# The combining stage of a routed layer: marks from a ratio of probabilities, all on VectorE, sequences in pairs

### What is the reference?

```python
def _collect(eo_b, ei_b, pos_b, tk_b):
    out = eo_b[ei_b, pos_b]
    return jnp.sum(tk_b[..., None] * out, axis=1)

def _layernorm(x, axis=-1, eps=1e-05):
    m = jnp.mean(x, axis=axis, keepdims=True)
    v = jnp.var(x, axis=axis, keepdims=True)
    return (x - m) / jnp.sqrt(v + eps)

y = jax.vmap(_collect)(expert_outputs, indices, positions, top_k_probs)
x = _layernorm(x + y)
```

### Which lines change?

The first and the second probability are no longer both written into the mark matrix: VectorE computes their ratio once for all tokens, the matrix holds 1 at the first slot and the ratio at the second, and the first probability is applied as a factor when the residual is added, one instruction for each sequence instead of one for four. The matrix takes two VectorE instructions for a sequence, the second of which compares and adds; GpSimd keeps the power only. Turning, copying and gathering go by pairs of sequences, with a copy of 1024 columns over two PSUM banks. Some rings become three deep.

```diff
--- before.py
+++ after.py
@@ -1347,73 +1347,71 @@
 
 def build_combine(core, given, slot_read, prob, iota256):
     nc = core.nc
-    TURN_BANK, Y_BANK, X_BANK = 0, 2, 4
+    TURN_BANK, Y_BANK, X_BANK = 0, 4, 6
+    PAIRS = B // 2
     with Stage(core, "combine") as st:
-        c1 = st.sb("c1", [T, 4, SLOTS])
+        inv = st.sb("inv", [T, B])
+        ratio = st.sb("ratio", [T, B])
         c2 = st.sb("c2", [T, 4, SLOTS])
         cw = st.sb("cw", [T, 4, SLOTS])
-        both = st.sb("both", [128, 4, 4, 128])
+        both = st.sb("both", [128, 3, 2, 4, 128])
         z = st.sb("z", [T, 3, GB, C])
         stats = st.sb("stats", [T, 2, GB, 6])
-        mv = st.sb("mv", [T, 2, GB, 2])
+        mv = st.sb("mv", [T, 3, GB, 2])
         ve = st.sb("ve", [T, 2, GB])
-        rstd = st.sb("rstd", [T, 2, GB])
-        offset = st.sb("offset", [T, 2, GB])
-        first_here = st.sem("first_here")
-        first_marked, second_marked, cw_ready, turned, both_done, y_ready, z_done = (st.sem(n) for n in (
-            "first_marked", "second_marked", "cw_ready", "turned", "both_done", "y_ready", "z_done"))
+        rstd = st.sb("rstd", [T, 3, GB])
+        offset = st.sb("offset", [T, 3, GB])
+        inverted, ratio_done, marked, cw_ready, turned, both_done, y_ready, z_done = (st.sem(n) for n in (
+            "inverted", "ratio_done", "marked", "cw_ready", "turned", "both_done", "y_ready", "z_done"))
         stat_done, mv_done, ve_done, rstd_done, offset_done, x_done, x_turned, xT_done = (st.sem(n) for n in (
             "stat_done", "mv_done", "ve_done", "rstd_done", "offset_done", "x_done", "x_turned", "xT_done"))
-        STEPS = B + 12
+        STEPS = PAIRS + 7
 
         def group_at(t, lag):
 
-            n, r = divmod(t - lag, GB)
+            n, r = divmod(t - lag, 2)
             return n if r == 0 and 0 <= n < NG else None
+
+        def pair_bank(p):
+            return TURN_BANK + 2 * (p % 2)
 
         with nc.Block() as block:
             @block.gpsimd
             def _(pool):
                 st.clear_retired(pool)
-
-                def mark_first(b):
-
-                    if b >= 4:
-                        pool.wait_ge(cw_ready, b - 3)
-                    nc.gpsimd.tensor_scalar(c1[:, b % 4, :], iota256[:, :], slot_read[:, b, 0:1], prob[:, b, 0:1], ALU.is_equal,
-                                            ALU.mult).then_inc(first_marked, 1)
-
-                def rsqrt(n):
+                for n in range(NG):
                     pool.wait_ge(ve_done, n + 1)
-                    nc.gpsimd.tensor_tensor(rstd[:, n % 2, :], ve[:, n % 2, :], core.pow_half[:, :], ALU.pow).then_inc(rstd_done, 1)
-
-                for t in range(STEPS):
-                    if t < B and t % 3 != 2:
-                        mark_first(t)
-                    n = group_at(t, 8)
-                    if n is not None:
-                        rsqrt(n)
+                    if n >= 3:
+                        pool.wait_ge(x_done, GB * (n - 2))
+                    nc.gpsimd.tensor_tensor(rstd[:, n % 3, :], ve[:, n % 2, :], core.pow_half[:, :], ALU.pow).then_inc(rstd_done, 1)
 
             @block.tensor
             def _(pe):
-                def turn(b):
-                    pe.wait_ge(cw_ready, b + 1)
-                    if b >= 2:
-                        pe.wait_ge(both_done, b - 1)
-                    for s in range(2):
-                        nc.tensor.transpose(core.psum[:, TURN_BANK + b % 2, s * 128:(s + 1) * 128], cw[:, b % 4, s * 128:(s + 1) * 128], core.ident[:, :])
-                    for s in range(2):
-                        mm = nc.tensor.transpose(core.psum[:, TURN_BANK + b % 2, (2 + s) * 128:(3 + s) * 128], given[:, b, 8 * s:8 * s + 8, :].rearrange("p e s -> p (e s)"), core.ident[:, :])
+                def turn(p):
+                    if p >= 2:
+                        pe.wait_ge(both_done, p - 1)
+                    for k in range(2):
+                        for s in range(2):
+                            nc.tensor.transpose(core.psum[:, pair_bank(p) + k, (2 + s) * 128:(3 + s) * 128],
+                                                given[:, 2 * p + k, 8 * s:8 * s + 8, :].rearrange("p e s -> p (e s)"), core.ident[:, :])
+                    for k in range(2):
+                        b = 2 * p + k
+                        pe.wait_ge(cw_ready, b + 1)
+                        for s in range(2):
+                            mm = nc.tensor.transpose(core.psum[:, pair_bank(p) + k, s * 128:(s + 1) * 128], cw[:, b % 4, s * 128:(s + 1) * 128],
+                                                     core.ident[:, :])
                     mm.then_inc(turned, 1)
 
-                def gather(b):
-                    n, j = b // GB, b % GB
-                    pe.wait_ge(both_done, b + 1)
-                    if j == 0 and n >= 2:
-                        pe.wait_ge(z_done, n - 1)
-                    for s in range(2):
-                        mm = nc.tensor.matmul(core.psum[:, Y_BANK + n % 2, j * C:(j + 1) * C], both[:, b % 4, s, :], both[:, b % 4, 2 + s, :],
-                                              start=(s == 0), stop=(s == 1))
+                def gather(p):
+                    n, h = p // 2, p % 2
+                    pe.wait_ge(both_done, p + 1)
+                    if h == 0 and n >= 2:
+                        pe.wait_ge(z_done, GB * (n - 1))
+                    for k in range(2):
+                        j = 2 * h + k
+                        for s in range(2):
+                            mm = nc.tensor.matmul(core.psum[:, Y_BANK + n % 2, j * C:(j + 1) * C], both[:, p % 3, k, s, :], both[:, p % 3, k, 2 + s, :],
+                                                  start=(s == 0), stop=(s == 1))
                     mm.then_inc(y_ready, 1)
 
                 def turn_x(n):
@@ -1425,28 +1423,28 @@
                     mm.then_inc(x_turned, 1)
 
                 for t in range(STEPS):
-                    if t < B:
+                    if t < PAIRS:
                         turn(t)
-                    if 0 <= t - 2 < B:
-                        gather(t - 2)
-                    n = group_at(t, 11)
+                    if 0 <= t - 1 < PAIRS:
+                        gather(t - 1)
+                    n = group_at(t, 6)
                     if n is not None:
                         turn_x(n)
 
             @block.scalar
             def _(act):
-                def copy_both(b):
-                    act.wait_ge(turned, b + 1)
-                    if b >= 4:
-                        act.wait_ge(y_ready, b - 3)
-                    nc.scalar.activation(both[:, b % 4, :, :], core.psum[:, TURN_BANK + b % 2, :].rearrange("p (s t) -> p s t", s=4),
+                def copy_both(p):
+                    act.wait_ge(turned, p + 1)
+                    if p >= 3:
+                        act.wait_ge(y_ready, p - 2)
+                    nc.scalar.activation(both[:, p % 3, :, :, :], core.psum[:, pair_bank(p):pair_bank(p) + 2, :].rearrange("p k (s t) -> p k s t", s=4),
                                          ACT.Identity).then_inc(both_done, 1)
 
                 def normalise(n):
                     act.wait_ge(offset_done, n + 1)
                     for j in range(GB):
-                        nc.scalar.activation(core.x[:, n * GB + j, :], z[:, n % 3, j, :], ACT.Identity, bias=offset[:, n % 2, j:j + 1],
-                                             scale=rstd[:, n % 2, j:j + 1]).then_inc(x_done, 1)
+                        nc.scalar.activation(core.x[:, n * GB + j, :], z[:, n % 3, j, :], ACT.Identity, bias=offset[:, n % 3, j:j + 1],
+                                             scale=rstd[:, n % 3, j:j + 1]).then_inc(x_done, 1)
 
                 def copy_xT(n):
                     act.wait_ge(x_turned, n + 1)
@@ -1454,78 +1452,85 @@
                                          ACT.Identity).then_inc(xT_done, 1)
 
                 for t in range(STEPS):
-                    if t < B:
+                    if t < PAIRS:
                         copy_both(t)
-                    n = group_at(t, 9)
+                    n = group_at(t, 5)
                     if n is not None:
                         normalise(n)
-                    n = group_at(t, 11)
+                    n = group_at(t, 6)
                     if n is not None:
                         copy_xT(n)
 
             @block.vector
             def _(dve):
                 def mark_second(b):
-                    if b % 3 == 2:
-                        nc.vector.tensor_scalar(c1[:, b % 4, :], iota256[:, :], slot_read[:, b, 0:1], prob[:, b, 0:1], ALU.is_equal,
-                                                ALU.mult).then_inc(first_here, 1)
-                    nc.vector.tensor_scalar(c2[:, b % 4, :], iota256[:, :], slot_read[:, b, 1:2], prob[:, b, 1:2], ALU.is_equal,
-                                            ALU.mult).then_inc(second_marked, 1)
-
-                def weights(b):
-                    if b % 3 == 2:
```

(65 more changed lines are left out.)

### What does the profiler show before the change?

One profiled execution on the slowest core, in us unless ns is written; L12 is line 12 of the kernel. 1 busy time (PEld: TensorE's weight loads), 2 busy tenths in 40 slices (PEclk: granted clock), 3 DMA queues, 4 the chain that ended last, 5 costly groups with the idle time before them and its releaser, 6 DMA issues. The chain is left out here.

```text
span 1305.4 us, 27643 instructions
## 1 busy us (share of the span) xinstructions
PE 1122.6 (86%) x10294; PEld 883.3 (68%) x10295; DVE 971.7 (74%) x2377; ACT 867.9 (66%) x1652; POOL 544.8 (42%) x601
## 2 busy tenths in 40 slices
PE   7649999984786699999969999999999847888886
PEld 3327777774335477777768888888988735666664
DVE  5947777653857589999936777777777838999996
ACT  5627888851345578888835666666676627888885
POOL 3956767620027323333320111011111166999994
PEclk9958999985889799999979999999999959999999
DMA  4000000002000200000010000000000000000000
GB/s 109 1 7 2 2 3 2 2 3 49 1 1 1 57 2 2 2 2 2 2 32 1 1 2 1 2 1 2 2 1 2 1 3 1 10 11 9 18 10 17
DMA packets 23255, 12.20 MB, mean 9 GB/s; under 512 B 8906, under 2 KB 22806, under 8 KB 23126
## 3 DMA queue, kind: packets, MB, share of 16 engines
q1 hardware_dynamic: 22550, 10.44, 3.3%
q10 hardware_dynamic: 576, 0.00, 0.0%
HBM read 8.34 MB, written 2.10 MB: 8 GB/s over the span
## 5 line engine op out<-in xcount | busy, mean ns | idle before, releaser
L1613 POOL TENSOR_TENSOR xattn_rstd<-xattn_ve,pow_half 128x1 f32<-128x1 f32 x32 | 17.6, 550 | 333.6 <-DVE xattn_ve L1852 333.6
L1815 DVE TENSOR_REDUCE xattn_negmax<-psum 128x4 f32<-128x308 f32 x128 | 61.2, 478 | 92.9 <-PE psum L1688 92.9
L1756 ACT ACTIVATE xattn_uv<-psum 128x616 f32<-128x616 f32 x124 | 84.8, 684 | 41.4 <-PE psum L1665 41.4
L1761 ACT ACTIVATE xattn_sc<-xattn_sc 128x308 f32<-128x308 f32 x128 | 58.9, 460 | 64.3 <-DVE xattn_sc L1822 60.7
L698 POOL TENSOR_TENSOR xattn_sc<-xattn_sc,xattn_negmax 128x616 f32<-128x616 f32 x64 | 77.7, 1214 | 52.1 <-DVE xattn_negmax L982 52.1
L1665 PE MATMUL psum<-ctxT,xattn_at 96*128 96x154 f32 x512 | 89.5, 297 | 1.5 <-DVE xattn_bt L1868 1.4
L1688 PE MATMUL psum<-xattn_uv,xT 128*128 128x308 f32 x256 | 87.6, 423 | 0.9 <-DVE xattn_uv L1871 0.9
L921 ACT ACTIVATE attn_pT<-psum 128x1024 f32<-128x1024 f32 x64 | 65.3, 1020 | 34.3 <-PE psum L799 34.3
L987 DVE TENSOR_REDUCE attn_negmax<-psum 128x8 f32<-128x1024 f32 x64 | 77.7, 1215 | 13.8 <-PE psum L781 13.8
L1665 PE MATMUL psum<-ctxT,xattn_bt 96*128 96x154 f32 x512 | 87.9, 294 | 0.0
L987 DVE TENSOR_REDUCE ffn_negmax<-psum 128x8 f32<-128x1024 f32 x64 | 78.0, 1219 | 8.0 <-PE psum L781 8.0
(11 more groups left out here) (322 smaller groups left out, 3349.5 us busy)
## 6 DMA issues: line engine op xcount, KB each, us to landing
x<-in_x_dram SPq DMA_DIRECT2D x8, 256.0 KB, 4.7
out_dram<-x SPq DMA_DIRECT2D x8, 256.0 KB, 2.6
front_cin<-in_ctx_dram SPq DMA_DIRECT2D x4, 231.0 KB
w_gate<-in_L_ffn_w_gate_dram SPq DMA_DIRECT2D x1, 512.0 KB, 4.4
w_up<-in_L_ffn_w_fc_dram SPq DMA_DIRECT2D x1, 512.0 KB, 6.6
w_down<-in_L_ffn_w_proj_dram SPq DMA_DIRECT2D x2, 256.0 KB, 5.9
xattn_wq<-in_L_xattn_Wq_dram SPq DMA_DIRECT2D x1, 512.0 KB, 4.5
xattn_wo<-in_L_xattn_Wo_dram SPq DMA_DIRECT2D x1, 512.0 KB, 7.4
```

What stands on the lines that cost most here:

```text
L1613: nc.gpsimd.tensor_tensor(rstd[:, b % 2:b % 2 + 1], ve[:, b % 2:b % 2 + 1], core.pow_half[:, 0:1], ALU.pow).then_inc(rstd_done, 1)
L1756: nc.scalar.activation(uv[:, n % 2, :, :, 2 * nk * j:2 * nk * (j + 1)], core.psum[:, bank:bank + 2, 0:WIDE].rearrange("p u (b k) -> p u b ...
L1761: nc.scalar.activation(probabilities(u), probabilities(u), ACT.Exp, scale=scale).then_inc(p_ready, 1)
L1815: nc.vector.tensor_reduce(negmax[:, u % 2, :], scores(u), X_AXIS, ALU.max, negate=True).then_inc(max_step, 1)
```

### What were the times without the change?

| what | value |
|---|---|
| time, median of 3 runs | 1303.58 us |
| profiled execution, its own time | 1307.2 us |
| profiled execution, span | 1305.4 us |
| mean granted TensorE clock | 0.939 |
| busy, whole span | PE 1122.6 us (86%), DVE 971.7 us (74%), ACT 867.9 us (66%), POOL 544.8 us (42%) |
| first mark of the combining stage starts | 381.19 us |
| last mark matrix summed, start | 433.10 us |
| next stage's first instructions | 443.41 us |
| busy from 388 to 434 us (46 us) | PE 32.27 us, DVE 35.58 us, ACT 28.24 us, POOL 32.02 us |

### Faster or slower?

Run time went down by 0.97%.

The change takes the kernel from a median of 1305.61 us to 1292.96 us (1291.19 to 1294.47, 4 runs each): a ratio of 0.9903, 95% interval 0.9874 to 0.9932. That is faster by about 12.7 us.

The account below looks back on a forecast made before the run. VectorE was taken to pace the stage of about 62 us. Savings of 12.3 + 1, less 1.8, 1.8 and 0.6, gave 9.1 us, taken as 10.5 for the pairs: 1293 us, range 1288 to 1299.

Parts of the forecast that it names:

- The wait for GpSimd, 8.9 us: In the stage, VectorE stands still for first marks that GpSimd makes at 1460 ns each; removing this saves 8.9 us.
- Ten first marks, about 3.4 us, and perhaps 1 us of slowed marks: VectorE's ten first marks go, 0.34 us apart, about 3.4 us; its slower marks may go too, perhaps another microsecond.
- The compare-and-add instead of the sum of two marks, 1.8 us: On VectorE, a 418 ns sum becomes a 474 ns two-operation instruction, 32 times, adding up to 1.8 us.
- The residual sum in 32 pieces, 1.8 us: On VectorE, 8 instructions of 685 ns become 32 of 128 columns: 6.7 us against 4.9, 1.8 more.
- The prediction's 0.21: Time charged per 128-column residual sum piece on VectorE: about 0.29 us less 0.08 of overlap, 0.21 us.
- Reciprocal and ratio, 0.6 us: Ahead of the stage's first mark, the reciprocal and the ratio add some 0.6 us.
- The tail "a little longer": The stage's last 10 us keep their chain of statistics, power, normalising and turning, a little longer for the split sum.
- "The pairs leave TensorE and ScalarE less exposed", from 9.1 to 10.5 us: In the stage, pairs leave both engines less exposed to single late marks, so the saving was raised from 9.1 to 10.5 us.
- The rival in which pairs run as one serial round: Marks, turning, copying, gathering in series: 16 pairs 67 us, stage 77 against 62, about 1318 us; chance of slower 0.05.

### Why the prediction came out right, and where its reasons were off

The main cause: VectorE paces the stage, and the change both shortens its list and keeps it from waiting. It no longer waits for marks from GpSimd (8.9 us before), and a later place of the residual sum in its list keeps a wait for gathered sums from taking that wait's place. Neither half is enough. With the ratio marks alone the stage took 57.21 us, since VectorE waited 6.7 us for gathered sums; with pairs and the new order alone it took 59.60, since the 8.8 us for GpSimd stayed; with both 51.41, against 62.22 before. The forecast was 1293 us, the median came out at 1292.96, and the stage fell by 10.8 us where 10.5 was taken. That the two totals meet to a tenth is luck: the forecast went down from a median of 1303.58, while the whole kernel fell by 12.7 from 1305.61. By its terms:

- **The wait for GpSimd, 8.9 us.** It went, as said.
- **Ten first marks, about 3.4 us, and perhaps 1 us of slowed marks.** Both hold in size. The second marks went from 441 to 407 ns, which over 32 is 1.1 us. With 21 marks that nobody read put back on GpSimd, the stage took 1.0 us more, but most of that lay in the instruction for the offsets (164 to 287 ns over eight, 1.0 us); VectorE's marks lengthened only at the start, where a shorter wait for the first sum made up for it (1.6 us to 0.3).
- **The compare-and-add instead of the sum of two marks, 1.8 us.** 472 ns against 418, over 32: 1.7 us.
- **The residual sum in 32 pieces, 1.8 us.** This term was mis-sized. A piece of 128 columns lasted 344 ns, not 0.29 us, and four take 1.04 us of VectorE (404.22 to 405.26 in the timeline below), so 8.3 us in eight groups against 4.9: 3.4 us more, not 1.8. The prediction's 0.21 holds for a plain sum: in the kernel before, one of 128 columns out of PSUM lasted 280 ns, and a plain instruction of that size started 0.21 us before the next (the two lines below this list). The factor adds some 0.05 us to each of 32, much as the two operations add 54 ns to a mark; the prediction charged that to the marks and not to the sum. The Trainium skill ("VectorE: DVE Perf Modes", section "The TRN2 errata — SBUF-src ops pay a fixed extra latency per instruction") gives a VectorE instruction out of PSUM 120 cycles beside its columns at 0.96 GHz; by that a piece takes an estimated 258 ns. The trace agrees for this form, 260 ns from start to start, and not for the plain instruction, 210.
- **Reciprocal and ratio, 0.6 us.** 379.71 to 380.32 us: 0.61.
- **The tail "a little longer".** It was given no number; behind the last mark matrix it measured 2.04 us more (11.93 against 9.89); two groups' sums and statistics now stand behind that point, where one of the sums lay ahead of it before.
- **"The pairs leave TensorE and ScalarE less exposed", from 9.1 to 10.5 us.** This step failed as put. Single sequences with the same marks, and the sum one sequence later, took 51.15 us for the stage, as good as pairs. It also left out that VectorE, with less to do, would arrive at the residual sum before TensorE had gathered it. Left in the old order, that alone would have held the stage at 57.21 us and the kernel near 1298. The smaller marks' list and the new order were taken as one thing, and the total came out because both were in the change.

Added up, the named terms do not give the 10.8 us. On VectorE's timelines, each instruction counted from its start to the next start without waits, they come to 8.1 us: 8.9 for the wait, 3.5 for first marks and 1.1 for second, less 1.5 for compare-and-add, 3.3 for the sum and 0.6 for the ratio. The other 2.7 us lie in work that the prediction did not name. Statistics and aggregates took 9.0 us instead of 10.5, as the new order puts a mark between them (with the ratio marks in the old order they took 10.5 too). The offsets took 0.7 us instead of 1.8, and the rest is 0.1. So the 1.4 us that were added for the pairs made up by luck for a sum that was charged too little. The two plain instructions of 128 columns in the kernel before (start us, duration us, engine, line, operation):

```profile
654.04 0.29 DVE L1026 TENSOR_TENSOR branch<-psum,attn_rden 128x128 f32<-128x128 f32 x1
654.25 0.28 DVE L1033 TENSOR_TENSOR attn_z<-psum,x 128x128 f32<-128x128 f32 x1
```

The rival in which pairs run as one serial round did not come about: VectorE starts new marks while TensorE turns the previous ones, and a pair came every 2.63 us (half of 5.26), not every 4.2. A group of the changed kernel on VectorE, in the timeline:

```profile
402.54 0.48 DVE L1474 SCALAR_TENSOR_TENSOR combine_cw<-iota,slot_read,combine_c 128x256 f32<-128x256 f32 x1
...
402.94 0.41 DVE L1467 TENSOR_SCALAR combine_c<-iota,slot_read,combine_ratio 128x256 f32<-128x256 f32 x1
403.26 0.48 DVE L1474 SCALAR_TENSOR_TENSOR combine_cw<-iota,slot_read,combine_c 128x256 f32<-128x256 f32 x1
...
403.65 0.41 DVE L1467 TENSOR_SCALAR combine_c<-iota,slot_read,combine_ratio 128x256 f32<-128x256 f32 x1
...
404.14 0.16 DVE L1503 SCALAR_TENSOR_TENSOR combine_offset<-combine_mv,combine_rstd 128x4 f32<-128x4 f32 x1
...
404.22 1.12 DVE L1483 SCALAR_TENSOR_TENSOR combine_z<-psum,prob,x 128x128 f32<-128x128 f32 x4
...
405.26 0.86 DVE L1489 BATCH_NORM_STATS2 combine_stats<-combine_z 128x6 f32<-128x128 f32 x4
...
406.04 0.47 DVE L1474 SCALAR_TENSOR_TENSOR combine_cw<-iota,slot_read,combine_c 128x256 f32<-128x256 f32 x1
...
406.43 0.41 DVE L1467 TENSOR_SCALAR combine_c<-iota,slot_read,combine_ratio 128x256 f32<-128x256 f32 x1
...
406.75 0.37 DVE L1494 BATCH_NORM_AGGREGATE combine_mv<-combine_stats 128x2 f32<-128x6 f32 x4
```

No line carries an idle time: the steady stage is VectorE's list and nothing else, and no gap between marks and sum is left to fill. The measured 12.7 us of the whole kernel and the stage's 10.8 agree within the interval of the ratio; that the rest belongs to the change was not shown.

### What carries over to other kernels?

Before shortening the list of the engine that sets the pace, look at what it will reach earlier: a consumer placed a fixed number of steps behind its producer can become a wait as soon as the steps get shorter, here of 6.7 us. Move such a consumer a step later in the same change, and test the halves apart, since each can look weak while the other's wait is in place. Work split off to a slow helper engine is worth it only while nobody waits for it; here the pacing engine doing all marks itself saved 4.8 us of the stage even with the same number of mark instructions in all.

### What did the runs show of the hardware?

GpSimd and VectorE worked beside each other with little loss. With 21 marks that nobody read put on GpSimd (28.3 us busy of 39.6 us) VectorE's compare-and-add, which reads two tensors from SBUF, lasted 466 ns on average and 480 at most, against 472 without. The Trainium skill ("SBUF — State Buffer", section "SBUF: two separate sides") has VectorE instructions with two SBUF inputs and GpSimd instructions that read SBUF lock each other out for a whole instruction; no VectorE instruction of this kind was held back for anything like a mark of 1.28 us, so for VectorE the measurement decides against it here. Some single-input marks lengthened from 0.40 us, to 0.57 at most, and the instruction for the offsets, which reads two small tensors from SBUF, from 0.16 to 0.36 us while GpSimd was marking.
